# A two-layer graph attention kernel on eight cores: how many adjacency loads are in flight at a time

**Profiler page.** The page is one execution under the profiler, slowest core; times in us unless marked ns, Lnnn a source line. Parts: engine busy times, 40 slices in busy tenths (PEclk is TensorE's granted clock), DMA queues, the critical chain, the costliest instruction groups (busy, mean ns, idle before and its releaser), DMA issues.

```text
span 840.6 us, 22007 instructions; the slowest of 8 cores (834.7 to 840.6 us)
## 1 busy us (share of the span) xinstructions
PE 721.2 (86%) x9383; PEld 691.3 (82%) x9383; DVE 644.5 (77%) x1131; ACT 674.4 (80%) x796; POOL 166.0 (20%) x223
## 2 busy tenths in 40 slices
PE   1789799888788889999797879999986999999992
PEld 0589798788787879999797879999986999999892
DVE  5999988666765567977666567896689988888987
ACT  2968688867677679888877678989978899999962
POOL 4876301002101020112110020110201201113101
PEclk9999999999999999999999999999999999999997
DMA  8999999999999999999999999999999999999900
GB/s 149 87 88 85 88 89 87 87 88 86 87 85 87 87 86 89 88 88 88 87 83 87 86 89 86 88 86 87 84 88 88 87 86 86 88 87 86 83 8 13
DMA packets 21137, 71.02 MB, mean 84 GB/s; under 512 B 3632, under 2 KB 3760, under 8 KB 20912
## 3 DMA queue, kind: packets, MB, share of 16 engines
q0 software_dynamic: 19008, 67.12, 94.8%
q1 hardware_dynamic: 1488, 2.36, 0.9%
q10 hardware_dynamic: 544, 0.13, 0.1%
HBM read 270.66 MB, written 0.26 MB: 322 GB/s over the span
## 4 chain that ended last, share of the span: by engine, by line
DMA 41%; DVE 26%; PE 25%; issue 4%; ACT 2%; POOL 1%; DVEq 0%; SPq 0%; POOLq 0%; ACTq 0%
DMA adj_sb<-adj_t 40%; PE acc L607 24%; DVE minus_sb L884 7%; DVE plus_sb L891 6%; DVE stage L933 2%; ACT minus_sb L760 2%; DMA x_sb<-x_rows 2%; PE acc L651 1%; DVE stage L950 1%; DVE minus L898 1%; DVE sums L940 1%; DVE stage L906 1%; DVE sum_part L1176 0%; DVE stage L964 0%; PE acc L636 0%
## 5 line engine op out<-in xcount | busy, mean ns | idle before, releaser
L760 ACT ACTIVATE minus_sb<-u_rows,uv 128x1024 int8<-128x1024 f32 (+1 forms) x640 | 574.1, 971 | 85.5 <-PE acc L607 72.6
L607 PE MATMUL acc<-plus,plus_sb 128*128 128x195 bf16 x4512 | 437.6, 249 | 80.6 <-DVE plus_sb L891 68.5
L607 PEld LDWEIGHTS acc<-plus,plus_sb 128*128 128x128 fp8e4 x4512 | 384.2, 98 | 102.2 <-issue 95.1
L607 PE MATMUL acc<-minus,minus_sb 128*128 128x130 f16 x4544 | 312.5, 221 | 3.3 <-DVE minus_sb L884 3.3
L607 PEld LDWEIGHTS acc<-minus,minus_sb 128*128 128x128 fp8e4 x4544 | 285.4, 98 | 5.4 <-issue 2.7
L884 DVE TENSOR_TENSOR minus_sb<-minus_sb,adj_sb 128x1024 int16<-128x1024 int16 x224 | 159.3, 711 | 111.5 <-DMA adj_sb<-adj_t 80.4
L891 DVE TENSOR_TENSOR plus_sb<-adj_sb,minus_sb 128x1024 int16<-128x1024 int16 x224 | 157.1, 702 | 37.5 <-PE acc L607 16.4
L424 POOL DMA_DIRECT2D adj_sb<-adj_t x108 | 56.1, 520 | 567.3 <-DVE plus_sb L891 550.7
L760 ACT ACTIVATE minus_sb<-u_rows,other_uv 128x1024 int8<-128x1024 f32 x48 | 51.5, 1140 | 5.3 <-PE acc L607 4.7
L884 DVE TENSOR_TENSOR minus_sb<-minus_sb,own_adj 128x1024 int16<-128x1024 int16 x60 | 49.4, 829 | 3.5 <-ACT minus_sb L760 3.3
L891 DVE TENSOR_TENSOR plus_sb<-own_adj,minus_sb 128x1024 int16<-128x1024 int16 x58 | 42.0, 724 | 2.0 <-PE acc L607 0.9
(11 more groups left out here) (195 smaller groups left out, 393.5 us busy)
## 6 DMA issues: line engine op xcount, KB each, us to landing
adj_sb<-adj_t POOLq DMA_DIRECT2D x108, 512.0 KB, 33.0
own_adj<-adj_t POOLq DMA_DIRECT2D x16, 512.0 KB, 33.9
adj_sb<-adj_t POOLq DMA_DIRECT2D x8, 256.0 KB, 30.7
x_sb<-x_rows SPq DMA_DIRECT2D x1, 1024.0 KB, 13.7
x_sb<-x_rows SPq DMA_DIRECT2D x1, 768.0 KB, 8.0
x_sb<-x_rows SPq DMA_DIRECT2D x1, 256.0 KB, 4.4
out<-stage SPq DMA_DIRECT2D x2, 128.0 KB, 2.1
a_row<-a_row ACTq DMA_DIRECT2D x1, 64.0 KB, 5.3
```

Source lines behind the costliest of these rows:

```text
L607: ins = nc.tensor.matmul(acc[:, bank + b // per_bank, place:place + cols], masks[:, j, column:column + P], parts[:, first + j, :, :].rearr ...
L760: ins = nc.scalar.activation(rows_view(t, minus_slot(t))[:, j, :], row, ACT.Sign, bias=v)
```

**Old kernel.**

- time, median of 2 runs: 843.85 us (843.84 to 843.87)
- the profiled execution's own time: 842.55 us
- its span, slowest core (core 0): 840.6 us
- spans of the 8 cores: 834.7 to 840.6 us
- granted TensorE clock, by core: 0.968 to 0.985
- busy share PE, DVE, ACT, POOL: 86%, 77%, 80%, 20%
- queue of the adjacency loads: 67.12 MB, 94.8% of 16 engines
- chain that ended last: DMA 41%, DVE 26%, PE 25%

**Task.**

```python
def _L0_gnn_ref(h, adj, a):            # _L1_gnn_ref: the same behind h = x @ W, slope 0.01, elu
    wh1 = h @ a[:D, :]
    wh2 = h @ a[D:, :]
    e = wh1 + wh2.T
    e = jnp.where(e > 0, e, ALPHA * e)
    scores = jnp.where(adj > 0, e, MASK_VAL)
    attention = jax.nn.softmax(scores, axis=1)
    return jax.nn.relu(attention @ h)

x = _layernorm(x + _L0_gnn_ref(x, adj, L0_gnn_a), axis=-1)
x = _layernorm(x + _L1_gnn_ref(x, adj, L1_gnn_W, L1_gnn_a), axis=-1)
```

**Change tried.** From load 22 on, GpSimd issues load n only when load n-3 has landed whole (n-2 for n of 112 and above); the wait for the slot stays. The places at which GpSimd's diagonals and `minus_parts` are put between loads are counted with 3 in place of 6.

```diff
+AHEAD_LOADS, AHEAD_LAST, NARROW = 3, 2, 16
...
-MINUS_BEHIND = {min(OF_UNIT_LOADS[u + 1] + ADJ_SLOTS + places_before, GROUPS * BATCHES - 1): u
+MINUS_BEHIND = {min(OF_UNIT_LOADS[u + 1] + AHEAD_LOADS + places_before, GROUPS * BATCHES - 2): u
...
+                if n >= BATCHES + ADJ_SLOTS:
+
+                    before = n - (AHEAD_LAST if n >= GROUPS * BATCHES - NARROW else AHEAD_LOADS)
+                    pool.wait_ge(adj_loaded[before % LOADS], 16 * (before // LOADS + 1))
+                    if before >= GROUPS * BATCHES - HALVED:
+                        pool.wait_ge(half_loaded[before - (GROUPS * BATCHES - HALVED)], 16)
...
-                    pass_of, place = divmod(n - ADJ_SLOTS, BATCHES)
+                    pass_of, place = divmod(n - AHEAD_LOADS, BATCHES)
```

**After the run.** The edit hardly moved the run time (+0.3%).

| | before | changed |
|---|---|---|
| time, median | 842.71 us (27 runs) | 845.26 us (28 runs) |
| ratio | | 1.003, interval 1.0023 to 1.0037 |
| span of the slowest core in the profile | 840.6 us (core 0) | 843.7 us (core 1) |
| DMA in the chain that ended last | 41% | 79% |

The changed kernel is 2.55 us slower. The difference is small, but its interval leaves out 1.

A forecast was written before the change was run, and what follows sets the result against it. The prediction took the kernel to be bound by its adjacency loads where the change acts. It summed 0 us from bytes, 0 from flights and perhaps 1 us either way to 843.5 us, range 838 to 850.

The forecast's parts named there:

- the loads bound the kernel: Where the change acts, adjacency tile loads bound the kernel: 87 GB/s, DMA share 1.02 in the middle stretch.
- The flights would fall to some 18 us and that alone would move nothing: Adjacency loads: median flight of 32.8 us falls to some 18 us as the queue shortens; 0 us gained.
- one load, about 6 us, is still ahead of the new one, so the engines should not run dry: Last 16 loads: one load, about 6 us of service, is ahead at an issue, so DMA engines stay fed.
- GpSimd's own work, 2.7 us between loads, less than either cushion: GpSimd between loads: three operations, about 2.7 us, less than the 12 us or 6 us of service still ahead.
- The last issue near 786 us, the end of the stream near 798 us: End of stream: last issue moves from 775.2 us to near 786, stream still ends near 798 us.
- The tail behind the stream is untouched: After the last loads: the change leaves the tail behind the stream's end as it was.
- The way to 892 us: Last 16 loads: if none lands under 18.0 us, 3 us lost each, 48 us; slower by over 2% given 0.05.

**Why the prediction missed the side on which the time fell.**

The forecast was 843.5 us, no change: three loads in flight, and two in the last 16, would feed the DMA engines as well as six. The changed kernel takes 845.26 us where the kernel before takes 842.71 us, 1.003 times (1.0023 to 1.0037).

**The main cause is the limit of two in the last 16 loads.** With it taken out and everything else of the change kept, the kernel ran at 1.0001 and 1.0014 times the kernel before (0.9988 to 1.0014, 0.9994 to 1.0033), on two other chips; with it alone, and GpSimd's small work at the end placed as in the change, at 1.0022 (1.0008 to 1.0037); the whole change, on the same chip as the 1.0001, at 1.0032 (1.0015 to 1.005). Without the limit of two the share of time that the DMA engines work between 700 and 725 us is 0.96 to 1.02 on the eight cores of that chip, with it 0.83 to 0.94.

**That the loads bound the kernel** was right: the stream is at a DMA share of 1.02 and 87 GB/s before and, up to 560 us, after. But these are the bytes that land in SBUF, one for each element of the matrix. The matrix lies in memory as int32, not as int8, and the loads convert it on the way. The profile before counts four times the 67.12 MB that land:

```profile
HBM read 270.66 MB, written 0.26 MB: 322 GB/s over the span
```

At four bytes read for one landed, 87 GB/s are an estimated 348 GB/s of reads. Which side limits the stream no run here tells.

**The flights would fall to some 18 us and that alone would move nothing:** right. The median went from 32.8 to 18.0 us, and with the limit of three kept to the end no difference in time shows.

**The step that failed is "one load, about 6 us, is still ahead of the new one, so the engines should not run dry".** It took the 16 DMA engines for one server. In the kernel before, the last engine reports a load 8.7 us after the first (638.2 against 629.5 us, load 100). The Trainium skill, DMA: Bandwidth & Descriptors, section "Why a DMA increments its semaphore by 16 and not by 1", has the engines finish independently and only the full count of 16 mean that the data has landed; the trace agrees that they do not finish together, with those 8.7 us. A wait for a whole landing is a wait for the slowest engine: with one load of 6.2 us behind it, an engine that leads by 8.7 us has nothing left to do. Their idle time is most of the dip in the DMA engines' share (0.52 and 49 GB/s at 710 to 715 us on core 1), but the masks wait for the last engine, and the leaders' idle time alone didn't hold that one up: with two in flight from load 22 on it reported load 100 at 648.1 us, and at 646.9 to 648.0 us in three kernels with longer queues there. In the last 16 loads the last engine ran short too: at an issue it still had 12 to 27 us of work on core 1 before (loads 103 to 127); when loads 112 and 113 were issued it was 5.1 and 3.1 us there, and for load 113 1.7 to 3.5 us on the eight cores. Load 113 then landed 7.7 us after load 112 on core 1 and 7.6 us in the mean, where 6.2 us is the rule. The last piece of the stream came 1.7 us later in the mean of the cores and 3.4 us later on the slowest (806.3 to 809.7 us), whose span grew by 3.1 us.

**GpSimd's own work, 2.7 us between loads, less than either cushion (the work still queued at an issue, 12 or 6 us):** true of the operations (the lines shown make 2.5 us, 759.51 to 762.05), but the prediction left out what they wait for. Before load 106 of the changed kernel GpSimd sat 6.55 us waiting for layer 1's factors, 11.0 us between two issues. With three loads in flight the last engine still had 6.4 us of work when load 106 was issued (core 1), and a kernel with that hold and the limit of three alone ran at 1.0001. With two in flight throughout it had 0.6 us left behind the same hold (core 4), and that kernel took 1.0102 times the kernel before. And load 113 is issued 3.1 us after all that it is known to wait for, in the kernel before (699.8 against 696.7 us) as in the changed one (710.9 against 707.8 us). Before, 12.1 us of work were still queued when it was issued, and hid it; now it comes out of the 6.2 us for which load 112 alone is left, and 3.1 us remain. What GpSimd does in these 3.1 us no run shows.

**The last issue near 786 us, the end of the stream near 798 us:** wrong twice over. The rate of a stretch of 40 us doesn't show where the last piece of the stream lands: that was at 806.3 us already before, and 10 GB/s are left in the stretch behind 800 us. With the end at 809.7 us the last load is issued at 798.4 us.

**The tail behind the stream is untouched:** right in its work, but it didn't say that TensorE and the last landing reached the last unit's first sum nearly together. Before, TensorE came last, at 809.24 us; the last piece landed at 806.3 us, and with the 2.7 us from landing to that sum (809.7 to 812.4 us in the changed kernel) it would have come at 809.0 us. So a later stream had 0.2 us of slack to spend on that core.

**The way to 892 us,** if no load could land in less than the 18.0 us seen: refuted. With a short queue a load of 512 KB landed whole 9.2 us after its issue (713.2 to 722.4 us, load 112 with the limit of two alone). The 18.0 us had been queueing. They were also those of one core: core 5 of the same profile had a flight of 12.3 us already before.

**Not settled:** the gap between the limit of two alone (1.0022) and the whole change (1.0032) is inside their intervals; whether it is the step from three to two or the late issue of load 113 that costs more wasn't tried apart, and with the step four loads later the kernel ran at 1.001 (0.9996 to 1.0024), which leaves both open. The landings speak for the late issue. With the step at load 116, where no issue is late, the last engine took 31.3 us from load 115 to 120, and 31.6 us without any step. With two in flight throughout, so without a step, it took 27.4 us from load 111 to 115, and 24.7 us with three; load 113 was issued there with 0.1 to 2.0 us of its work left.

**Partly luck:** that the time came within 2 us of the forecast. The reasoning that one load ahead suffices was used for the last 16 loads alone; with two in flight from load 22 on the kernel took 1.0102 times the kernel before.

**What to carry to other kernels.**

When a transfer is issued on a landing, count the cushion from the last DMA engine's report and in the time of one transfer, and take off what the issuing engine may be held for in between. Here a hold of 11 us left 6.4 us of work with three loads in flight and cost nothing that shows; a hold of that kind left 0.6 us with two; and one load ahead did not hide an issue that was 3.1 us late. Work that is placed by the number of an issue moves when the issue moves: with the limit of two and the small work left at its old places the kernel took 1.0133 and 1.015 times, 15.0 us of it a wait of ScalarE for that work, and with the places mended 1.0022. A queue longer than needed cost nothing here: halving the flights gained no time, since the rate of the stream stayed as it was.

**What the runs showed of the hardware.**

The DMA engines of a core drift apart on a saturated stream: with six slots the last engine reported load 22 some 4.9 us after the first (155.5 against 150.6 us), load 60 6.9 us and load 120 9.1 us after it, and with three loads in flight load 100 8.0 us after it. With two loads in flight they stayed within 2.2 to 2.4 us at loads 60, 100 and 120, at no cost to the last one's pace up to load 100.

A load that meets a nearly empty queue takes longer than its turn, by no fixed amount. With two in flight throughout, load 105 was issued with 0.2 to 3.1 us of the last engine's work left and landed 5.9 to 10.6 us after load 104, 8.4 us in the mean of the cores. Load 113 of the changed kernel was issued with 1.7 to 3.5 us left and landed 6.6 to 8.5 us after load 112, 7.6 us in the mean. A fuller queue gives one every 6.2 us. From issue to whole landing these loads took 7.6 to 11.3 us.
